# Rope's swapped halves read from the plain projection by half-height VectorE operations

## The chip, the cores and the metric

One core of one Trainium2 chip runs the whole kernel. The metric is the device time of one execution in microseconds, lower is better. Times of the kernel before are from three runs; the rows are from one more execution that was profiled.

## The reference, cut to what matters

The model has two attention layers and two feed-forward layers over 32 sequences of 512 tokens with 256 channels. The change touches the first attention, where 128 of the 256 channels of queries and keys get a rotary embedding:

```python
def _apply_rope(x, cos, sin):
    d = x.shape[-1]
    x1, x2 = (x[..., :d // 2], x[..., d // 2:])
    rot = jnp.concatenate([-x2, x1], axis=-1)
    return x * cos + rot * sin

cq, ckv = _gelu(x @ wq + bq), _gelu(x @ wkv + bkv)
q_c, k_c = cq @ wqc + bqc, ckv @ wkc + bkc
q_r, k_r = x @ wqr + bqr, x @ wkr + bkr
v = (ckv @ wv + bv).reshape(b, s, H, HD).transpose(0, 2, 1, 3)
q_r, k_r = _apply_rope(q_r, cos, sin), _apply_rope(k_r, cos, sin)
q = _gelu(jnp.concatenate([q_c, q_r], axis=-1))   # then split into 16 heads of 16
k = _gelu(jnp.concatenate([k_c, k_r], axis=-1))
scores = jnp.einsum('bhqd,bhkd->bhqk', q, k) * scale   # causal mask, softmax, times v
```

Each head has 16 channels, so heads 0 to 7 come from `q_c` and `k_c` and heads 8 to 15 from `q_r` and `k_r`.

## The kernel before

The engines run one loop over the 32 sequences, each engine its own program, joined by semaphores. Within a sequence all engines pass through the same stages: norm, the first attention's projections, attention(0), its output projection, norm, the experts, norm, the second attention, norm. Channels lie on the 128 partitions and the 512 tokens along a row, so a projection `channels(use, at)` is one PSUM bank of 128 by 512. A product of high precision is three matmuls (high by high, high by low, low by high) for each of the two halves of the 256 input channels: six matmuls for each projection from the normed input.

Seven PSUM banks form a ring. The list `ring_uses` names every use in the order in which TensorE fills them; use n sits in bank n modulo 7. `wait_free` holds TensorE until the use seven places earlier has been read, `freed(use)` is the semaphore by which the reader releases it, and `wait_full`, `wait_read` are the readers' waits.

In the first attention's projections TensorE makes `c` (the input of both latent vectors), then `qc` and `kc`, then `qr`, `qs`, `kr`, `ks`, the values and two "fill" tiles of the last layer's input patterns (`FILL["stack0"]`), and then waits at the head of attention(0) until `stacked[0]` tells that heads 0 to 7 have been loaded. `qs` and `ks` are `qr` and `kr` with the two 64-channel halves swapped: the weights and biases were swapped on the host, so that the swapped half lies on the same partitions as the plain one.

VectorE, in order: it splits `c` into a high and a low part, splits the activated `qc` and `kc` (`split_qk(0, k)`), does rope for q and for k (L744 to L760: plain times cosine plus swapped times signed sine), adds the bias to the values, splits what rope and ScalarE's GELU made (`split_qk(1, k)`), and then takes the row maxima of attention(0)'s scores at L689.

SyncE, in order: `stack(0, 0)` stores the split `qc` and `kc` to memory (L429) and loads them back in the layout of the scores as `q_stack` and `k_stack` (L435, L442); `stack(0, 1)` does the same for rope's heads 8 to 15, which the scores need from the 33rd one on.

Of the kernel before, what the change touches and what calls it, by code (L numbers as in the profile page):

```python
# [10 lines left out]
ALU = mybir.AluOpType  # L11
# [3 lines left out]
P = 128  # L15
# [32 lines left out]
W_QR = _cols(CC * P)  # L48
W_QS = _cols(CC * P)
W_KR = _cols(CC * P)  # L50
W_KS = _cols(CC * P)
# [89 lines left out]
def ring_uses():  # L141

    def attention(layer):
        return [use_of(layer, i) for i in ITEMS[layer] if i[0] != "pv"]

    def norm(n):
        return [("x", n, cc) for cc in range(CC)]

    def fill(place):
        return [("f", n) for n in FILL[place]]  # L150

    uses = fill("start") + norm(0) + [(n,) for n in ("c", "qc", "kc", "qr", "qs", "kr", "ks")]
    uses += [("v", 0, i) for i in range(2)] + fill("stack0")
    uses += attention(0) + [("o", 0, i) for i in range(2)]
    uses += fill("norm1") + norm(1) + [("logits",)]
    for e in range(NEXP):
        uses += [("g", e)] + [("router",)] * (e == 0) + [("u", e)]
        if e == 2:
            uses += fill("router")
        if e:  # L160
            uses += [("d", e - 1, i) for i in range(2)]
    uses += [("d", NEXP - 1, i) for i in range(2)] + [("conv", i) for i in range(2)]
    uses += fill("norm2") + norm(2) + [("qk", hf, n) for hf in range(2) for n in range(2)] + [("v", 1, i) for i in range(2)]
    uses += fill("stack1")
    uses += attention(1) + [("o", 1, i) for i in range(2)]
    uses += fill("norm3") + norm(3)
    return {u: n for n, u in enumerate(uses)}
# [33 lines left out]
def build_layers(nc, top, sem, acts_sum, ident, x, wpack, wff, cpack, rpack, rope, out):  # L201

    with ExitStack() as ctx:
# [7 lines left out]
        cols = sb("cols", [P, C_COLS])  # L211
        rows = sb("rows", [P, R_COLS])
        cos_sin = sb("cos_sin", [P, 2, S])
# [84 lines left out]
        comp = sb("comp", [P, S])  # L298
# [33 lines left out]
        def signal(name, per, step=1):  # L332
            signals.append(Signal(sem(name), per, step))
            return signals[-1]
# [12 lines left out]
        comp_lo_made = signal("comp_lo_made", 1)  # L347
        roped = signal("roped", 2)
        rope_gelu = signal("rope_gelu", 2)
        rope_term = signal("rope_term", 4)  # L350
        qk_hi_made = signal("qk_hi_made", 8)
        qk_lo_made = signal("qk_lo_made", 4)
        q_stored = signal("q_stored", 4, SEM_DMA)
# [22 lines left out]
        def bank(use):  # L376
            return ring[:, USE[use] % BANKS, :]
# [9 lines left out]
        def freed(use):  # L387
            return bank_free[USE[use] % BANKS].sem

        def wait_full(eng, b, use):  # L390

            u = USE[use]
            eng.wait_ge(bank_full[u % BANKS], b * ROUNDS[u % BANKS] + u // BANKS + 1)

        def wait_read(eng, b, use):

            u = USE[use]
            wait_for(eng, bank_free[u % BANKS], b, u // BANKS + 1)

        def wait_for(eng, sig, b, n):  # L400
            eng.wait_ge(sig.sem, sig.after(b, n))
# [227 lines left out]
        def _(dve):  # L629
            for n, s in enumerate(signals):  # L630
                nc.vector.memset(first_step[:, n:n + 1], 0.0).then_inc(s.sem, s.step)
            with dve.Fori(0, B) as b:
# [108 lines left out]
                    wait_read(dve, b, use)  # L741
                    split_qk(0, k)

                for k, (use, swapped, bias) in enumerate(((("qr",), ("qs",), C_BQR), (("kr",), ("ks",), C_BKR))):  # L744
                    wait_full(dve, b, use)
                    nc.vector.scalar_tensor_tensor(out=full[:, 1, k, :], in0=bank(use), scalar=cols[:, bias:bias + 1],
                                                   in1=cos_sin[:, 0, :], op0=ALU.add, op1=ALU.mult)\
                        .then_inc(freed(use), 1)
                    wait_full(dve, b, swapped)
                    if k:  # L750
                        wait_for(dve, roped, b, k)
                    else:
                        wait_for(dve, comp_lo_made, b, 1)
                    nc.vector.scalar_tensor_tensor(out=comp[:, :], in0=bank(swapped),
                                                   scalar=cols[:, bias + 1:bias + 2], in1=cos_sin[:, 1, :],
                                                   op0=ALU.add, op1=ALU.mult).then_inc(freed(swapped), 1)
                    wait_read(dve, b, use)
                    wait_read(dve, b, swapped)
                    nc.vector.tensor_tensor(full[:, 1, k, :], full[:, 1, k, :], comp[:, :], ALU.add)\
                        .then_inc(roped.sem, 1)  # L760
                add_values(0, R_BV0)
# [123 lines left out]
        def _(pe):  # L885
            with pe.Fori(0, B) as b:
# [83 lines left out]
                def fill(tiles):  # L970

                    for n in tiles:
                        use = ("f", n)
                        wait_free(pe, b, use)
                        for cc in range(CC):
                            last = nc.tensor.matmul(bank(use), wf[:, cc, n * P:(n + 1) * P], xt3[:, cc, :],  # L976
                                                    start=cc == 0, stop=cc == CC - 1)
                        last.then_inc(filled(use), 1)
# [57 lines left out]
                for use, at in ((("qc",), W_QC), (("kc",), W_KC)):  # L1036
                    wait_free(pe, b, use)
                    product(bank(use), [weight(at, P)], [(comp_hi[:, :], comp_lo[:, :])]).then_inc(filled(use), 1)
                for use, at in ((("qr",), W_QR), (("qs",), W_QS), (("kr",), W_KR), (("ks",), W_KS)):
                    channels(use, at)  # L1040
                for i in range(2):
                    use = ("v", 0, i)
# [378 lines left out]
```

## Time and profile before

| | us |
|---|---|
| runs | 8611.29, 8647.86, 8653.99 |
| median | 8647.86 |
| span of the profiled execution | 8609.7 |

The span runs from the first to the last instruction of the profiled execution; what the runs' times hold beside it can't be read from the page. A row of the order of time gives the start, the duration, the engine with the line, the operation with output and inputs, and in brackets the idle time of the engine before it with what ended it. SPq is SyncE's queue; its rows are the issues of DMAs, not the transfers. A row of a window gives its length, then the busy time of each engine with the number of instructions, then the mean granted clock of TensorE (1.00 is 2.4 GHz, 0.50 is 1.2 GHz), the mean share of the DMA engines and GB/s.

### The profile page before, as it was taken

The page shows a single profiled execution, that of the slowest core. Times are in us where ns is not written, and L with a number is a line of the kernel's source. Part 1 is how long each engine was busy: PE and PEld are TensorE (multiplying, and loading weights), DVE is VectorE, ACT ScalarE, POOL GpSimd, SP SyncE. Part 2 cuts the span into 40 slices and gives each one's busy share as a digit, 9 for nine tenths or more (in the row PEclk, how much of TensorE's full clock was granted, in tenths as well). Part 3 has the DMA queues.
Part 4 walks back from the last instruction along what each step waited for, and adds up shares of the span by engine and source line. Part 5 has one row for each costly group of instructions (what it writes and reads, how often), then busy time and mean ns, then how long its engine had stood idle before and what let it go on. Part 6 is the DMA issues. An engine that isn't in the chain of part 4 may idle for free. (4 is left out here: it accounts for less than half of the span.)

```text
span 8609.7 us, 106564 instructions
## 1 busy us (share of the span) xinstructions
PE 6802.5 (79%) x34801; PEld 4135.8 (48%) x34801; DVE 5002.5 (58%) x10002; ACT 3311.5 (38%) x7077; POOL 1058.6 (12%) x820
## 2 busy tenths in 40 slices
PE   6888888888878888888888888888888888888512
PEld 4555455555445555454555554455554445555300
DVE  5556556555655655565565556555565655555677
ACT  2443343344434334434433443443444344344300
POOL 2101111110111111011111101111110111111000
PEclk8888898899889889888989898988898888888755
DMA  3122212212221221222122122112112211221203
GB/s 86 32 55 53 50 36 53 54 32 55 53 52 34 53 52 34 55 53 51 35 52 54 32 55 53 46 37 55 49 38 55 53 42 42 55 48 39 74 29 137
DMA packets 265696, 435.19 MB, mean 51 GB/s; under 512 B 27168, under 2 KB 96288, under 8 KB 264480
## 3 DMA queue, kind: packets, MB, share of 16 engines
q1 hardware_dynamic: 248096, 409.76, 20.7%
q10 hardware_dynamic: 16896, 16.78, 0.6%
q8 instruction: 352, 5.77, 0.3%
q14 instruction: 352, 2.88, 0.1%
HBM read 254.46 MB, written 167.77 MB: 49 GB/s over the span
## 5 line engine op out<-in xcount | busy, mean ns | idle before, releaser
L689 DVE TENSOR_REDUCE neg_max<-ring 128x1 f32<-128x512 f32 (+2 forms) x4096 | 2129.7, 581 | 837.3 <-PE ring L938 416.6
L554 ACT ACTIVATE probs<-ring 128x512 f32<-128x512 f32 (+3 forms) x4096 | 1807.8, 528 | 751.2 <-PE ring L952 397.3
L935 PE MATMUL ring<-k_stack,q_stack 126*128 126x512 f32 (+2 forms) x4096 | 1507.2, 471 | 309.7 <-DMA k_stack<-qk_dram 272.1
L935 PEld LDWEIGHTS ring<-k_stack,q_stack 126*128 126x128 f32 x4096 | 882.2, 224 | 927.8 <-issue 459.8
L949 PE MATMUL ring<-q_stack,k_stack 128*128 128x512 f32 (+3 forms) x4096 | 1274.7, 417 | 7.9 <-DMA q_stack<-comp_lo 3.0
L976 PE MATMUL ring<-xt,wf 128*128 128x512 f32 x2048 | 1032.7, 642 | 186.2 <-issue 151.9
L965 PE MATMUL o_bank<-probs,values 128*32 128x512 f32 (+3 forms) x8192 | 925.4, 527 | 20.0 <-ACT probs L554 16.6
L949 PEld LDWEIGHTS ring<-q_stack,k_stack 128*128 128x128 f32 x4096 | 791.3, 200 | 282.0 <-issue 160.0
L470 POOL TENSOR_TENSOR rstd<-var_eps,half_neg 128x4 f32<-128x4 f32 x128 | 130.2, 1017 | 6325.4 <-DVE var_eps L647 6325.4
L518 ACT ACTIVATE ring<-ring 128x512 f32<-128x512 f32 x512 | 298.2, 582 | 1351.3 <-PE ring L976 1350.3
L905 PE MATMUL ring<-xt_hi,wh 128*128 128x512 f32 (+1 forms) x1152 | 538.3, 467 | 201.3 <-DVE xt_lo L658 201.3
L976 PEld LDWEIGHTS ring<-xt,wf 128*128 128x128 f32 x2048 | 394.5, 206 | 559.3 <-issue 512.4
L905 PE MATMUL ring<-wh,qk 128*128 128x256 f32 x1024 | 249.4, 324 | 354.8 <-DVE qk L786 354.8
L905 PE MATMUL ring<-xt_lo,wh 128*128 128x512 f32 (+1 forms) x1152 | 520.4, 452 | 0.0
L905 PE MATMUL ring<-xt_hi,wl 128*128 128x512 f32 (+1 forms) x1152 | 515.4, 447 | 0.0
L938 PE MATMUL ring<-mask_q,identb 128*128 128x128 bf16 x2048 | 507.9, 250 | 0.0
L952 PE MATMUL ring<-mask_k,identb 128*128 128x128 bf16 x2048 | 455.2, 230 | 0.0
L905 PEld LDWEIGHTS ring<-xt_hi,wh 128*128 128x128 f32 (+1 forms) x1152 | 253.3, 220 | 295.8 <-issue 169.4
L905 PEld LDWEIGHTS ring<-wh,qk 128*128 128x128 f32 x1024 | 196.1, 222 | 399.3 <-issue 323.1
L704 DVE RECIPROCAL recips<-ring 128x16 f32<-128x16 f32 x256 | 63.1, 246 | 552.3 <-PE ring L1012 552.3
L695 DVE TENSOR_TENSOR comp_lo<-ring,comp_hi 4x512 fp32r<-4x512 f32 x256 | 172.9, 675 | 286.8 <-ACT comp_hi L544 286.7
L602 ACT ACTIVATE qk<-probs 128x512 fp32r<-128x512 f32 x128 | 80.8, 631 | 627.7 <-DVE probs L782 627.7
(173 smaller groups left out, 8999.4 us busy)
## 6 DMA issues: line engine op xcount, KB each, us to landing
qk_dram<-qk SPq DMA_DIRECT2D x256, 512.0 KB, 3.4
q_stack<-qk_dram SPq DMA_DIRECT2D x768, 128.0 KB, 4.3
k_stack<-qk_dram SPq DMA_DIRECT2D x384, 256.0 KB, 6.7
x_in<-in_x ACTq DMA_DIRECT2D x32, 512.0 KB, 3.5
out<-xr SPq DMA_DIRECT2D x32, 512.0 KB, 2.9
tiles<-out SPq DMA_DIRECT2D x32, 512.0 KB, 8.0
out<-tiles SPq DMA_DIRECT2D x32, 512.0 KB, 7.8
piw<-in_piw_t SPq DMA_DIRECT2D x16, 512.0 KB, 4.8
```

The costliest lines, as they stand in the source:

```text
L470: nc.gpsimd.tensor_tensor(rstd[:, :], var_eps[:, :], half_neg[:, :], ALU.pow)\
L518: nc.scalar.activation(bank(use), bank(use), ACT.Gelu, accum_out=acts_sum[:, n, bass.ds(b, 1)]).then_inc(freed(use), 1)
L554: nc.scalar.activation(probs[:, n % 2, j, q0:S], bank(use)[:, q0:S], ACT.Exp, scale=SCALE)\
L689: nc.vector.tensor_reduce(neg_max[:, hf, hh // 4, qt, hh % 4:hh % 4 + 1], bank(use)[:, 0:keys], AX.X, ALU.max, negate=True).then_inc(freed ...
L695: nc.vector.tensor_tensor(max_lo, bank(use)[0:4, :], max_hi.bitcast(F32), ALU.subtract).then_inc(freed(use), 1)
L905: last = nc.tensor.matmul(dst, l, r, start=n == 0, stop=n == len(terms) - 1)
L935: last = nc.tensor.matmul(bank(use)[:, 0:keys], q_stack[0:SHIFT, hf, hh, qt * P:(qt + 1) * P], k_stack[0:SHIFT, hf, hh // 2, 0:keys], star ...
L938: last = nc.tensor.matmul(bank(use)[:, qt * P:keys], identb[:, :], mask_q[:, :], start=False, stop=True)
L949: last = nc.tensor.matmul(bank(use)[:, q0:S], k_stack[:, hf, hh // 2, kt * P:(kt + 1) * P], q_stack[:, hf, hh, q0:S], start=True, stop=not ...
L952: last = nc.tensor.matmul(bank(use)[:, q0:q0 + P], identb[:, :], mask_k[:, :], start=False, stop=True)
L965: last = nc.tensor.matmul(o_bank[32 * j:32 * j + 32, q0:S], values[:, kt, h * VW:h * VW + 32], probs[:, n % 2, j, q0:S], start=kt == 0, st ...
L976: last = nc.tensor.matmul(bank(use), wf[:, cc, n * P:(n + 1) * P], xt3[:, cc, :], start=cc == 0, stop=cc == CC - 1)
```

## The change

TensorE no longer makes `qs` and `ks`, and the two uses leave the ring's list. The operation that multiplies the swapped half by the sine becomes two operations of 64 partitions each: one reads the upper 64 partitions of the plain projection's bank and writes the lower 64 of `comp`, the other the reverse. The bank is released after the second of them. The first operation of rope, which used to release it, now signals `rope_term`, and the addition waits for that and for the bank's release. The swapped weights are still loaded, though nothing reads them; the swapped biases are still used.

```diff
-    uses = fill("start") + norm(0) + [(n,) for n in ("c", "qc", "kc", "qr", "qs", "kr", "ks")]
+    uses = fill("start") + norm(0) + [(n,) for n in ("c", "qc", "kc", "qr", "kr")]
...
-        rope_term = signal("rope_term", 4)
+        rope_term = signal("rope_term", 2)
...
-                for k, (use, swapped, bias) in enumerate(((("qr",), ("qs",), C_BQR), (("kr",), ("ks",), C_BKR))):
+                halves = slice(0, P // 2), slice(P // 2, P)
+                for k, (use, bias) in enumerate(((("qr",), C_BQR), (("kr",), C_BKR))):
                     wait_full(dve, b, use)
                     nc.vector.scalar_tensor_tensor(out=full[:, 1, k, :], in0=bank(use), scalar=cols[:, bias:bias + 1],
                                                    in1=cos_sin[:, 0, :], op0=ALU.add, op1=ALU.mult)\
-                        .then_inc(freed(use), 1)
-                    wait_full(dve, b, swapped)
+                        .then_inc(rope_term.sem, 1)
                     if k:
                         wait_for(dve, roped, b, k)
                     else:
                         wait_for(dve, comp_lo_made, b, 1)
-                    nc.vector.scalar_tensor_tensor(out=comp[:, :], in0=bank(swapped),
-                                                   scalar=cols[:, bias + 1:bias + 2], in1=cos_sin[:, 1, :],
-                                                   op0=ALU.add, op1=ALU.mult).then_inc(freed(swapped), 1)
+                    for to, of in (halves, halves[::-1]):
+                        last = nc.vector.scalar_tensor_tensor(out=comp[to, :], in0=bank(use)[of, :],
+                                                              scalar=cols[to, bias + 1:bias + 2], in1=cos_sin[to, 1, :],
+                                                              op0=ALU.add, op1=ALU.mult)
+                    last.then_inc(freed(use), 1)
+                    wait_for(dve, rope_term, b, k + 1)
                     wait_read(dve, b, use)
-                    wait_read(dve, b, swapped)
                     nc.vector.tensor_tensor(full[:, 1, k, :], full[:, 1, k, :], comp[:, :], ALU.add)\
                         .then_inc(roped.sem, 1)
...
-                for use, at in ((("qr",), W_QR), (("qs",), W_QS), (("kr",), W_KR), (("ks",), W_KS)):
+                for use, at in ((("qr",), W_QR), (("kr",), W_KR)):
                     channels(use, at)
```

## Rows read from the trace of the kernel before

**Rows 1.** The page's first line and its busy times, with share of the span.

```profile
span 8609.7 us, 106564 instructions
...
PE 6802.5 (79%) x34801; PEld 4135.8 (48%) x34801; DVE 5002.5 (58%) x10002; ACT 3311.5 (38%) x7077; POOL 1058.6 (12%) x820
```

**Rows 2.** Groups by line and shape: count, busy us, mean ns, idle us before, releaser.

```profile
L935 PE MATMUL ring<-k_stack,q_stack 126*128 126x128 f32 x512 | 186.5, 364 | 106.9 <-DMA k_stack<-qk_dram 106.9
...
L695 DVE TENSOR_TENSOR comp_lo<-ring,comp_hi 4x512 fp32r<-4x512 f32 x256 | 172.9, 675 | 286.8 <-ACT comp_hi L544 286.7
...
L754 DVE SCALAR_TENSOR_TENSOR comp<-ring,cols,cos_sin 128x512 f32<-128x512 f32 x64 | 48.1, 752 | 43.7 <-PE ring L905 43.7
```

**Rows 3.** Order of time, TensorE, from `qr` to attention(0) of the 17th sequence.

```profile
4070.13 0.40 PE L905 MATMUL ring<-xt_hi,wh 128*128 128x512 f32 x1
...
4074.75 0.40 PE L905 MATMUL ring<-xt_hi,wl 128*128 128x512 f32 x1
...
4076.40 3.60 PE L976 MATMUL ring<-xt,wf 128*128 128x512 f32 x8
4083.22 0.32 PE L935 MATMUL ring<-k_stack,q_stack 126*128 126x128 f32 x1 [3.22 <-DMA k_stack<-qk_dram]
```

**Rows 4.** Order of time, VectorE, the same stretch.

```profile
4070.29 0.69 DVE L667 TENSOR_TENSOR qk<-full,qk 128x512 fp32r<-128x512 f32 x1
4071.03 0.75 DVE L746 SCALAR_TENSOR_TENSOR full<-ring,cols,cos_sin 128x512 f32<-128x512 f32 x1
4072.42 0.75 DVE L754 SCALAR_TENSOR_TENSOR comp<-ring,cols,cos_sin 128x512 f32<-128x512 f32 x1 [0.64 <-PE ring L905]
4073.21 0.69 DVE L759 TENSOR_TENSOR full<-full,comp 128x512 f32<-128x512 f32 x1
4073.82 0.74 DVE L746 SCALAR_TENSOR_TENSOR full<-ring,cols,cos_sin 128x512 f32<-128x512 f32 x1
...
4076.14 0.69 DVE L759 TENSOR_TENSOR full<-full,comp 128x512 f32<-128x512 f32 x1
...
4083.65 0.67 DVE L689 TENSOR_REDUCE neg_max<-ring 128x1 f32<-128x128 f32 x2 [3.37 <-PE ring L938]
```

**Rows 5.** Order of time, SyncE's DMA issues, the same stretch.

```profile
4075.40 1.37 SPq L442 DMA_DIRECT2D k_stack<-qk_dram  x3
4079.25 1.44 SPq L429 DMA_DIRECT2D qk_dram<-qk  x2
```

**Rows 6.** Window: the six microseconds ahead of the first score.

```profile
4077.20:4083.20 6.00, 2.80 (x7) 0.95 (x5) 3.02 (x7) 1.67 (x5) 0.00 (x0) 1.00 1.07 228
```

**Rows 7.** Waits: who waited for what, total us, times, longest us.

```profile
PE ring L976 <- issue: 151.9, 31, 5.2
...
DVE stats L635 <- issue: 111.3, 31, 3.8
```

**Rows 8.** Order of time, TensorE, first scores of attention(0) in three other sequences.

```profile
1824.93 0.47 PE L935 MATMUL ring<-k_stack,q_stack 126*128 126x128 f32 x1 [4.13 <-DMA k_stack<-qk_dram]
...
2074.09 0.32 PE L935 MATMUL ring<-k_stack,q_stack 126*128 126x128 f32 x1 [2.24 <-DMA k_stack<-qk_dram]
...
5344.97 0.47 PE L935 MATMUL ring<-k_stack,q_stack 126*128 126x128 f32 x1 [4.87 <-DMA k_stack<-qk_dram]
```

**Rows 9.** Windows: first score to out projection, five of 32 sequences; sum over 32.

```profile
1824.93:1888.15 63.22, 61.27 (x446) 38.51 (x447) 34.10 (x79) 31.57 (x79) 0.00 (x0) 0.95 0.19 37
2074.09:2134.69 60.60, 58.40 (x446) 36.68 (x447) 33.37 (x78) 31.56 (x79) 0.00 (x0) 1.00 0.19 38
...
4083.22:4148.50 65.28, 63.31 (x446) 39.42 (x447) 34.23 (x78) 31.56 (x79) 0.00 (x0) 0.92 0.18 36
...
5344.97:5409.34 64.37, 62.42 (x446) 39.35 (x447) 34.28 (x78) 31.56 (x79) 0.00 (x0) 0.93 0.18 36
5595.83:5662.64 66.81, 64.84 (x446) 40.60 (x447) 34.28 (x78) 31.44 (x79) 0.00 (x0) 0.90 0.18 34
...
sum 2058.70, PE 1994.09 PEld 1248.13 DVE 1089.45 ACT 1009.68 POOL 0.00; mean PE 62.32 PEld 39.00 DVE 34.05 ACT 31.55 POOL 0.00
```

## The prediction

> **What bounds the kernel now.** I read the page's span and its list of engines first, then the groups by line and shape, then the order of time of one of the 32 sequences, engine by engine, and last the waits and windows of the whole attention. The span is 8609.7 us, and no engine is busy for all of it [rows 1], so what a change is worth depends on the wait that ends last at its place. The order of time on TensorE [rows 3] shows the place. After the matmuls of `qc` and `kc` come the 24 of `qr`, `qs`, `kr`, `ks` (six each, the last at 4074.75), then 12 short ones of the values and eight of two fills, which end at 4080.00 (4076.40 + 3.60). Then TensorE waits 3.22 us, until a DMA has filled `k_stack`, and only then does the first score of attention(0) start at 4083.22. Over all sequences this wait is 106.9 us, or 3.34 us each [rows 2].
>
> What does that DMA wait for? Its issue is at 4075.40 [rows 5], and it loads what VectorE's split of `qk` wrote, the last part of it at 4070.29 [rows 4], ahead of the first operation of rope at 4071.03. That split uses `qc` and `kc`, which TensorE made ahead of `qr`. So neither the dropped matmuls nor rope's operations stand between the input and the start of attention(0). VectorE is not late either: its first maximum comes at 4083.65, after 3.37 us of idle time that a score ended [rows 4].
>
> **TensorE: 12 matmuls go.** From 4070.13 to 4074.75 there are 21 matmuls of this kind, 20 steps in 4.62 us [rows 3], so 0.231 us a step. The last 12 of the 24 that run at this pace are gone in effect: 12 x 0.231 = 2.77 us a sequence, 89 us in 32, or 1.0% of the span. All of it stands in front of the wait for `k_stack`, so the wait grows from 3.34 to some 6.1 us and the first score stays where it is. What covers the edit is the load of the stacks; without that cover the 2.77 us would be a gain. The 0.40 us of one matmul in those rows is no step, because matmuls overlap. PSUM costs nothing: a bank of the ring is still taken again seven uses later, and `qr` and `kr`, freed one operation later than now, are taken again by scores, which start some 10 us after that.
>
> **VectorE: two full-height operations become four of half height.** A half-height operation works on 64 partitions and 512 columns. The trace has none, but height alone shortens nothing: 4 partitions by 512 take 675 ns at L695 [rows 2], 128 by 512 take 0.69 us at L759 [rows 4]. I take the 752 ns of the full-height one, L754, for each half [rows 2]. What the engine pays is the step from start to start. A dependent pair takes 0.79 (4072.42 to 4073.21), one without dependence 0.61 for an operation of 0.69 (4073.21 to 4073.82) [rows 4], so I estimate 0.67 for one of 0.75. The two added operations cost 2 x 0.67 = 1.34 us a sequence. What goes is rope's wait for `qs` and `ks`: 43.7 us in 32 sequences, 1.37 each [rows 2]; `kr` now comes where `qs` came, over a microsecond before it is needed. From the start at 4071.03 the last addition comes after 0.67 + 0.67 + 0.79 + 0.61 + 0.67 + 0.67 + 0.79 = 4.87, at 4075.90 in place of 4076.14 [rows 4]. Rope ends 0.24 us earlier here. The new wait for `rope_term` stands behind two later operations and is over when it is reached; behind it on VectorE are the values, the second split and the maxima, which have the 3.37 us.
>
> In the rows above every step between two operations without dependence is taken as overlapped. The Trainium skill, VectorE: DVE Perf Modes, section on two Vector instructions with no wait between them, says that an instruction whose inputs or output start in another group of 32 partitions than those before it is held until the earlier ones have finished. By it the four halves would each step by about 0.79 and rope would end 0.24 us later than now in place of 0.24 earlier; no row here shows such an operation, and the 3.37 us of slack cover either.
>
> A half that reads one set of partitions and writes the other isn't in the trace at all. Its bounds are 0.67 and, as a guess of mine at twice the full-height operation, 1.50 us. At 1.50 VectorE ends 4 x 0.83 - 0.24 = 3.1 us later, still inside the 3.37 us. I take 0.67, the nearest row.
>
> **The DMAs move little.** The second stack's stores, issued at 4079.25 after the second split [rows 5], follow rope, so they move by about a quarter of a microsecond either way. The DMA engines are full in the wait, share 1.07 in its six microseconds [rows 6], so an earlier store can delay the end of the first stack's loads, by at most half of that: 0.12 x 32 = 4 us. Later stores would gain as little. I take zero.
>
> **Code loading.** TensorE and VectorE lose time at the head of each pass of the loop to no cause that the profile shows ("issue"): 151.9 and 111.3 us in 31 passes, longest 5.2 and 3.8 [rows 7]. The mean is 4.9 and 3.6, so passes differ from it by some 0.3 us, 10 us in all. The head of the loop stays as it is; I take zero and keep 10 us either way.
>
> **The clock is the one price.** A longer wait has a cost that the busy times don't show. Take attention(0) from its first score to the first sum with its output projection. Where TensorE had waited 2.24 us, the clock stayed at full (2.4 GHz) and this stretch took 60.60 us. Where it had waited 3.22, the clock fell to its lower level (1.2 GHz) for a part, the mean granted clock was 0.92, and it took 65.28 [rows 3, 8, 9]. A granted mean of 0.92 over 65.28 us is 65.28 x 0.08 x 2 = 10.4 us at half speed, so one of those costs 4.68 / 10.4 = 0.45 us. Over all 32 sequences the stretch has a mean of 2058.70 / 32 = 64.33 [rows 9], near the lowered cases: most sequences already pay.
>
> After the change each sequence waits some 6 us, longer than the waits of [rows 8], and I expect the few that now keep full clock to lose it. The nearest rows are the longer waits: 4.87 us with 64.37, 4.13 with 63.22 [rows 8, 9]. So a longer wait doesn't by itself keep the clock down for longer inside the stretch: 0.93 over 64.37 us is 9.0 us at half speed, against the 10.4 above. The longest stretch of all took 66.81 [rows 9]. I take 65.0, between 64.37 and 65.28: 0.67 us a sequence more than now, 32 x 0.67 = 21 us. Bounds are every sequence at 63.22 (32 x -1.11 = -36 us) and every one at 66.81 (32 x 2.48 = +79 us).
>
> The Trainium skill, TensorE: Matmul & The Clock Gate, section on HAM oscillation, says that a loop whose waits for a DMA are long enough has its clock lowered in each pass and starts the next stretch slow. The rows agree for waits of 3.22 us and more, and not for 2.24. It speaks against this change, since work that is taken out ahead of such a wait makes the wait longer.
>
> **Sum.** Nothing gained on TensorE's path (89 us taken out, all of it turned into waiting), nothing on VectorE's, 21 us for the clock: 8609.7 + 21 = 8631 us of span. The median of the runs, 8647.86, is 38 us above the profiled span, and the runs spread from 8611.29 to 8653.99. If the fastest run was like the profiled one, only 1.6 us lie around the span, and the median run was slower inside it; part of that may be the same lowered stretches, which then have less to lose. I put 12 of the 21 us on the median: 8660 us, 0.14% more.
>
> **Rivals.**
> 1. *The clock costs more* (slower). The longer idle time leaves the clock low through more of the scores. The point from which it decides is 0.5% of 8648, 43 us or 1.35 us a sequence, so a mean stretch of 65.7. At 66.81 throughout the time would be 8727. For it: the 66.81 row. Against it: the 4.87 us wait has 64.37. Chance 0.12.
> 2. *The halves are dear* (slower). Crossing partitions costs so much that VectorE is late for the first maximum. That needs a step above 0.67 + (3.37 + 0.24) / 4 = 1.57 us; at 3.0 us it is 4 x 1.43 = 5.7 us a sequence, 183 us, and 8830. Nothing in the profile speaks for it. Chance 0.04.
> 3. *TensorE's time counts after all* (faster). If the load that ends the wait hung on the dropped matmuls by a queue that I don't see, the 2.77 us would come off: 8559. The issue times [rows 5] speak against it. Chance 0.05.
> 4. *The clock comes back sooner*: all stretches like that of the 4.13 us wait, -36 us, 8612. Some lowered stretches of now would become shorter. Chance 0.17, nearly all of it within 0.5%.
>
> The forecast has 0.62. About 0.5%, or 43 us, is what a measurement of this kernel can tell from no change. Faster by more than that: rival 3 and a small tail of rival 4, 0.07. Slower: rivals 1 and 2, 0.16. Same: 0.77. The range from 8606 to 8705 holds rival 4, the forecast with the bounds of code loading, and the nearer half of rival 1; rivals 2, 3 and the far part of 1 are left out.
>
> **What would show it.** In the changed kernel's profile the wait of the first score for `k_stack` should be near 6 us in place of 3.34, with the first score at the same distance from the split of `qk`; the half-height operations near 0.75 us each, VectorE's rope without idle time for TensorE, and the first maximum still waiting for TensorE by over 3 us. Every attention(0) should start at half clock, and its stretch should have a mean near 65.0. The prediction is wrong if the loads land earlier or later by over a microsecond, if the halves take over 1.57 us, or if the mean stretch moves by over 1.35 us.

## The result and the profile after

| | before | after |
|---|---|---|
| median of the runs, us | 8642.84 (4 runs) | 8681.70 (4 runs) |
| ratio, 95% interval | | 1.0062 [1.0046, 1.0078] |
| span of the profiled execution, us | 8609.7 | 8694.3 |

The changed kernel is 39 us slower by the medians, 0.45%; by the ratio of the runs it is 0.62%. The forecast was +12 us on the median, the range held the time, and the sign was the forecast's; but by the ratio the size lies beyond half a per cent, which had a chance of 0.16.

The first view is the page's span and engines after, to be held against [rows 1].

```profile
span 8694.3 us, 105668 instructions
...
PE 6789.6 (78%) x34417; PEld 4114.8 (47%) x34417; DVE 5061.9 (58%) x10066; ACT 3303.8 (38%) x7077; POOL 1056.4 (12%) x820
```

TensorE lost 384 matmuls, 12 in each of 32 sequences, but only 13 us of busy time (6802.5 to 6789.6), where twelve matmuls fewer should take some 89 us off. The rest of its matmuls took longer, and the mean granted clock of the whole execution fell from 0.871 to 0.858. VectorE gained 64 instructions and 59 us.

The groups by line and shape, after: the first score of each sequence with its wait, and the half-height operations (count, busy us, mean ns, idle us before).

```profile
L937 PE MATMUL ring<-k_stack,q_stack 126*128 126x128 f32 x512 | 192.8, 377 | 192.2 <-DMA k_stack<-qk_dram 192.2
...
L755 DVE SCALAR_TENSOR_TENSOR comp<-ring,cols,cos_sin 64x512 f32<-64x512 f32 x128 | 96.0, 750 | 3.0
```

The wait for `k_stack` is 192.2 / 32 = 6.01 us in place of 3.34 [rows 2], and a half-height operation takes 750 ns, as much as the full-height one (752).

The order of time after, of the same sequence as [rows 3] to [rows 5]: TensorE from the last matmul of `kr` to the first score, then VectorE's rope and first maximum, then SyncE's issues.

```profile
4113.16 0.40 PE L907 MATMUL ring<-xt_hi,wl 128*128 128x512 f32 x1
...
4114.81 3.60 PE L978 MATMUL ring<-xt,wf 128*128 128x512 f32 x8
4124.72 0.47 PE L937 MATMUL ring<-k_stack,q_stack 126*128 126x128 f32 x1 [6.31 <-DMA k_stack<-qk_dram]
```

```profile
4111.68 0.69 DVE L667 TENSOR_TENSOR qk<-full,qk 128x512 fp32r<-128x512 f32 x1
4112.29 0.75 DVE L747 SCALAR_TENSOR_TENSOR full<-ring,cols,cos_sin 128x512 f32<-128x512 f32 x1
4113.07 1.51 DVE L755 SCALAR_TENSOR_TENSOR comp<-ring,cols,cos_sin 64x512 f32<-64x512 f32 x2
4114.69 0.69 DVE L761 TENSOR_TENSOR full<-full,comp 128x512 f32<-128x512 f32 x1
4115.30 0.74 DVE L747 SCALAR_TENSOR_TENSOR full<-ring,cols,cos_sin 128x512 f32<-128x512 f32 x1
...
4117.62 0.69 DVE L761 TENSOR_TENSOR full<-full,comp 128x512 f32<-128x512 f32 x1
...
4125.36 0.29 DVE L689 TENSOR_REDUCE neg_max<-ring 128x1 f32<-128x128 f32 x1 [3.60 <-PE ring L940]
```

```profile
4116.79 1.37 SPq L442 DMA_DIRECT2D k_stack<-qk_dram  x3
...
4120.73 1.44 SPq L429 DMA_DIRECT2D qk_dram<-qk  x2
```

From the last operation of the split of `qk` the load is issued after 5.11 us (4111.68 to 4116.79), before as after, and the first score comes after 13.04 in place of 12.93. So in this sequence nothing that TensorE dropped brought the start of attention(0) forward.

Two stretches of the sequence did grow. The first is the one of [rows 9], from the first score of attention(0) to the first sum with its output projection: three of its 32 windows after, and the sum over all 32 (length, busy times, then TensorE's granted clock).

```profile
1327.50:1391.85 64.35, 62.39 (x447) 39.47 (x448) 34.29 (x79) 31.51 (x79) 0.00 (x0) 0.93 0.19 36
...
2605.16:2667.43 62.27, 60.30 (x447) 38.02 (x448) 33.89 (x78) 31.50 (x79) 0.00 (x0) 0.97 0.20 39
...
4124.72:4191.60 66.88, 64.90 (x447) 40.66 (x448) 34.29 (x79) 31.51 (x79) 0.00 (x0) 0.90 0.17 34
...
sum 2087.62, PE 2024.75 PEld 1273.02 DVE 1096.52 ACT 1008.13 POOL 0.00; mean PE 63.27 PEld 39.78 DVE 34.27 ACT 31.50 POOL 0.00
```

The sum is 28.9 us above that of before, the mean 65.24 in place of 64.33; no sequence stays at full clock, where three of 32 did.

The second stands in none of the prediction's rows: the end of the *second* attention, from the last score of attention(1) to the first sum with its output projection. One of 32 windows and the sum, before:

```profile
2006.67:2033.13 26.46, 24.28 (x148) 11.59 (x147) 6.24 (x14) 20.78 (x40) 0.00 (x0) 1.00 0.01 2
...
sum 847.06, PE 777.33 PEld 370.88 DVE 199.62 ACT 665.18 POOL 0.00; mean PE 24.29 PEld 11.59 DVE 6.24 ACT 20.79 POOL 0.00
```

and two of 32 and the sum after:

```profile
2023.85:2050.59 26.74, 24.32 (x148) 11.61 (x147) 6.23 (x13) 20.79 (x40) 0.00 (x0) 1.00 0.01 2
2278.92:2307.38 28.46, 26.03 (x148) 12.51 (x147) 6.24 (x14) 20.80 (x40) 0.00 (x0) 0.94 0.01 2
...
sum 875.42, PE 798.51 PEld 382.18 DVE 199.56 ACT 665.79 POOL 0.00; mean PE 24.95 PEld 11.94 DVE 6.24 ACT 20.81 POOL 0.00
```

Before, all 32 take 26.45 to 26.49 us at clock 1.00. After, the instructions are the same, but 20 sequences take some 26.7 us at full clock and 12 take 28.4 at 0.94. That is 28.4 us more, as much as in the first stretch, in a part of the kernel that the diff does not touch.

### The profile page after: what moved, and what is told of

It is laid out like the page before. It is cut to its first block and busy times, and to the rows that moved or that the text cites. A ratio compares the mean times of both kernels' runs of the same rounds, so it can differ in the third digit from the quotient of the medians.

```text
span 8694.3 us, 105668 instructions
## 1 busy us (share of the span) xinstructions
PE 6789.6 (78%) x34417; PEld 4114.8 (47%) x34417; DVE 5061.9 (58%) x10066; ACT 3303.8 (38%) x7077; POOL 1056.4 (12%) x820
## 5 line engine op out<-in xcount | busy, mean ns | idle before, releaser
L937 PE MATMUL ring<-k_stack,q_stack 126*128 126x512 f32 (+2 forms) x4096 | 1533.5, 477 | 395.5 <-DMA k_stack<-qk_dram 357.3
L937 PEld LDWEIGHTS ring<-k_stack,q_stack 126*128 126x128 f32 x4096 | 900.9, 228 | 1015.8 <-DMA k_stack<-qk_dram 410.3
L978 PE MATMUL ring<-xt,wf 128*128 128x512 f32 x2048 | 1056.5, 655 | 180.9 <-issue 150.2
L907 PE MATMUL ring<-xt_hi,wh 128*128 128x512 f32 (+1 forms) x1024 | 499.0, 487 | 206.7 <-DVE xt_lo L658 206.7
L907 PE MATMUL ring<-xt_lo,wh 128*128 128x512 f32 (+1 forms) x1024 | 478.4, 467 | 0.0
L907 PE MATMUL ring<-xt_hi,wl 128*128 128x512 f32 (+1 forms) x1024 | 472.5, 461 | 0.0
L907 PEld LDWEIGHTS ring<-xt_hi,wh 128*128 128x128 f32 (+1 forms) x1024 | 233.8, 228 | 294.7 <-DVE xt_lo L658 162.1
```

Source lines behind the costliest of these rows:

```text
L907: last = nc.tensor.matmul(dst, l, r, start=n == 0, stop=n == len(terms) - 1)
L937: last = nc.tensor.matmul(bank(use)[:, 0:keys], q_stack[0:SHIFT, hf, hh, qt * P:(qt + 1) * P], k_stack[0:SHIFT, hf, hh // 2, 0:keys], star ...
```

## The experiments

The theories by name. *The clock*: the longer wait at the head of attention(0) lowers it in every sequence, and nothing else matters. *The halves*: the crossing operations on VectorE cost time. *The ring*: two uses fewer in the list of PSUM banks put every later tile two banks back, and some wait elsewhere comes out differently. Before, the list has 339 uses, 3 modulo 7; after, 337, 1 modulo 7. Ratios are to the kernel before on the same chip. Each diff is against the changed kernel, unless the kernel before is named.

**All of TensorE's work kept** (`keep_pe_halves`). VectorE does the change's halves, TensorE still makes `qs` and `ks`, which nothing reads.

```diff
-    uses = ... [(n,) for n in ("c", "qc", "kc", "qr", "kr")]
+    uses = ... [(n,) for n in ("c", "qc", "kc", "qr", "qs", "kr", "ks")]
...
                     for to, of in (halves, halves[::-1]):
+                        if to is halves[1]:
+                            last.then_inc(freed(unread), 1)
...
-                for use, at in ((("qr",), W_QR), (("kr",), W_KR)):
+                for use, at in ((("qr",), W_QR), (("qs",), W_QS), (("kr",), W_KR), (("ks",), W_KS)):
```

> The changed kernel, but TensorE still makes qs and ks, which nobody reads; VectorE reads the swapped half from qr and kr by the two half-height operations, as in the change. So VectorE's part of the change alone. Theory A (the longer wait of TensorE lowers the clock at the head of attention(0)): the wait for k_stack is back near 3.3 us, a few sequences keep full clock, the stretch from the first score to the out projection has a mean near 64.3 us, and the time is that of the kernel before, 8643 us, within 0.3%. Rival B (VectorE's halves cost the time): as slow as the changed kernel, 8682 us or above, with VectorE late for the first maximum. Rival C (fewer uses in the ring of PSUM banks, and with them other waits and another place of the code, cost the time in later stages): as before, since the ring has its old length here.

8614.1 us, ratio 1.0000 [0.9986, 1.0014]. Its group of first scores:

```profile
L939 PE MATMUL ring<-k_stack,q_stack 126*128 126x128 f32 x512 | 187.2, 366 | 114.6 <-DMA k_stack<-qk_dram 114.6
```

The wait is 3.58 us, near that of before, and both stretches are as before (sums 2061.76 and 847.16). The halves cost nothing that can be measured; the loss comes from what TensorE dropped.

**TensorE's work dropped, its uses kept** (`drop_pe_tiny`). As the last one, but `qs` and `ks` are one matmul of eight columns each, so that the ring stays at 339.

```diff
+                    if use[0][1] == "s":
+                        wait_free(pe, b, use)
+                        nc.tensor.matmul(bank(use)[:, 0:8], wh[:, at:at + P], xt_hi[:, 0, 0:8], start=True, stop=True)\
+                            .then_inc(filled(use), 1)
+                    else:
+                        channels(use, at)
```

> As the run that keeps qs and ks, but each of the two is one matmul of 8 columns in place of six of 512; nobody reads them. The ring of banks keeps its old length, so every later use sits in the bank that it had before, and TensorE's work is as short as in the changed kernel. Theory A: wait near 6 us, every sequence starts attention(0) at half clock, stretch near 65.2 us in place of 64.3, some 0.9 us x 32 = 28 us more than before: 8671 us. Rival C: the stages behind attention(0), above all the tail of attention(1), which takes 0.9 us more a sequence in the changed kernel's profile, go back to the times of before; if they carry the whole loss, 8643 us. By A and C together: 8671 us, with the tail of attention(1) back at 26.5 us.

8641.17 us, ratio 1.0026 [1.0013, 1.0039]. The two sums of windows, attention(0)'s stretch and then the end of attention(1):

```profile
sum 2089.69, PE 2027.40 PEld 1269.65 DVE 1095.94 ACT 1008.88 POOL 0.00; mean PE 63.36 PEld 39.68 DVE 34.25 ACT 31.53 POOL 0.00
...
sum 847.07, PE 777.34 PEld 370.89 DVE 199.56 ACT 665.18 POOL 0.00; mean PE 24.29 PEld 11.59 DVE 6.24 ACT 20.79 POOL 0.00
```

The first stretch is as long as after the change (mean 65.30), with a wait of 6.11 us; the second is exactly as before. So the clock's part alone is 0.26%, 19 us on the medians (8641.17 against 8622.37 beside it), and the second stretch goes with the number of uses. The clock's price agrees: by the clock's records in the trace the lower level takes 10.47 us of the first stretch in the mean, in place of 8.24 before, and 2.23 us at the prediction's 0.45 are 1.0 us; the stretch is 0.97 us longer.

**The full-height operation without the swap** (`drop_pe_full_height`). This kernel leaves the swap of the halves in rope out; TensorE and the ring are as after the change.

```diff
-                    for to, of in (halves, halves[::-1]):
-                        last = nc.vector.scalar_tensor_tensor(out=comp[to, :], in0=bank(use)[of, :],
...
+                    nc.vector.scalar_tensor_tensor(out=comp[:, :], in0=bank(use), scalar=cols[:, bias + 1:bias + 2],
+                                                   in1=cos_sin[:, 1, :], op0=ALU.add, op1=ALU.mult)\
+                        .then_inc(freed(use), 1)
```

> The changed kernel with the two half-height operations replaced by one of full height that reads the plain projection without swapping its halves; the swap of rope is left out. So TensorE's part of the change without VectorE's added operations. Theory A and rival C: the time of the changed kernel, 8682 us within 0.3%, since VectorE's end has over 3 us of slack. Rival B: the time of before or below, 8643 us.

8658.79 us, ratio 1.0044 [1.0029, 1.0059], with a wait of 203.6 / 32 = 6.36 us and an end of attention(1) of 26.98 us in the mean. Rope takes 3.56 us in the mean, 5.34 after the change, and nothing comes of it. Its first three operations:

```profile
4102.15 0.75 DVE L746 SCALAR_TENSOR_TENSOR full<-ring,cols,cos_sin 128x512 f32<-128x512 f32 x1 [0.69 <-PE ring L904]
4102.82 0.74 DVE L753 SCALAR_TENSOR_TENSOR comp<-ring,cols,cos_sin 128x512 f32<-128x512 f32 x1
4103.66 0.69 DVE L758 TENSOR_TENSOR full<-full,comp 128x512 f32<-128x512 f32 x1
```

The interval overlaps the change's, so a small part for the halves isn't excluded by this run alone; `keep_pe_halves` leaves at most 0.14%.

**The ring turned in the kernel before** (`turn_ring_before`). Five placeholder uses of two eight-column matmuls each are added behind `ks`, so the list has 344 uses, like 337 one more than a multiple of seven. No work is dropped.

```diff
-    uses = ... [(n,) for n in ("c", "qc", "kc", "qr", "qs", "kr", "ks")]
+    uses = ... [(n,) for n in ("c", "qc", "kc", "qr", "qs", "kr", "ks", "u0", "u1", "u2", "u3", "u4")]
...
+                for n in range(5):
+                    use = (f"u{n}",)
+                    wait_free(pe, b, use)
+                    for told in (filled(use), freed(use)):
+                        nc.tensor.matmul(bank(use)[:, 0:8], wh[:, W_QS:W_QS + P], xt_hi[:, 0, 0:8], start=True, stop=True)\
+                            .then_inc(told, 1)
```

> The kernel before with five placeholder uses in the ring of banks behind ks, each two matmuls of 8 columns that nobody reads (some 1 us of TensorE in front of the wait for k_stack). The ring then has 344 uses in place of 339; modulo 7 that is the 337 of the changed kernel, and each later use sits in the bank that it has there. Theory C (the ring's turn costs time in the tail of attention(1)): from the last score of attention(1) to the first sum with its output projection at least 26.7 us in every sequence, as in the changed kernel, in place of 26.5, over 28 us where the clock falls there, though qs, ks and full-height rope are all there. Rival D (what counts there is the place of the code or the time at which the stage is reached): 26.5 us as before. In time: by C 8630 to 8650 us beside the 8622 of before; by D 8622 within 0.15%.

8642.8 us, ratio 1.0018 [1.0005, 1.0031]. Windows of the end of attention(1), two of 32 and the sum:

```profile
2026.11:2052.82 26.71, 24.32 (x148) 11.61 (x147) 6.24 (x14) 20.78 (x40) 0.00 (x0) 1.00 0.01 2
...
2530.66:2559.05 28.39, 26.00 (x148) 12.49 (x147) 6.24 (x13) 20.77 (x40) 0.00 (x0) 0.94 0.01 2
...
sum 871.46, PE 794.98 PEld 380.32 DVE 199.53 ACT 665.29 POOL 0.00; mean PE 24.84 PEld 11.88 DVE 6.24 ACT 20.79 POOL 0.00
```

The two lengths of the changed kernel, 26.7 and 28.4, appear in a kernel that has none of the change but the ring's turn. The first stretch stays as before (sum 2057.72). The order of time shows where the steady quarter of a microsecond arises, at two places: ScalarE's copy of `heads` out of `o_bank`, and VectorE's last product `xh` with the load of the transposes that take it; before,

```profile
2027.16 0.60 ACT L561 ACTIVATE heads<-o_bank 128x512 f32<-128x512 f32 x1 [1.19 <-PE o_bank L965]
...
2028.80 0.42 DVE L707 TENSOR_TENSOR xh<-ring,recips 128x256 f32<-128x256 f32 x1
2029.30 0.42 PEld L1021 LDWEIGHTS ring<-ident,xh 128*128 128x128 f32 x4 [1.06 <-issue]
```

after,

```profile
2044.44 0.60 ACT L561 ACTIVATE heads<-o_bank 128x512 f32<-128x512 f32 x1 [1.26 <-PE o_bank L967]
...
2046.08 0.42 DVE L707 TENSOR_TENSOR xh<-ring,recips 128x256 f32<-128x256 f32 x1
2046.76 0.42 PEld L1023 LDWEIGHTS ring<-ident,xh 128*128 128x128 f32 x4 [1.25 <-issue]
```

and with the ring turned:

```profile
2046.69 0.60 ACT L561 ACTIVATE heads<-o_bank 128x512 f32<-128x512 f32 x1 [1.27 <-PE o_bank L965]
...
2048.33 0.42 DVE L707 TENSOR_TENSOR xh<-ring,recips 128x256 f32<-128x256 f32 x1
2048.98 0.42 PEld L1021 LDWEIGHTS ring<-ident,xh 128*128 128x128 f32 x4 [1.22 <-issue]
```

From the start of `xh` to the load it is 0.50 us before, and 0.68 and 0.65 in the other two (median of 32 sequences 0.66 in both); ScalarE's wait ahead of `heads` grows by 0.07 to 0.08 us. Together that is nearly all of the difference between the usual lengths, 26.47 and some 26.7. In the trace's records of the sequencers (not counted as busy) a wait on a semaphore and an arithmetic instruction on a register stand in the first gap in every sequence of the two slower kernels, and an arithmetic instruction just ahead of `heads`; before and in `drop_pe_tiny` there are none at either place. So the ring's waits come out with more instructions here. The other kernels of this document sort in the same way: in the six profiles with 339 uses every end takes 26.45 to 26.49 us, in the six with 337 or 344 none takes less than 26.69. Which property of the turn does it (the bank itself, or how many uses a bank has in one pass) was not taken apart. That the slightly longer idle time is also what lets the clock fall in some sequences fits the rows (the 28.4 us windows have 0.94, and no sequence before fell), but it was not tried by itself.

**The change measured again** (`change_again`), unaltered, beside another 11 runs of before.

> The changed kernel once more, beside runs of the kernel before on the same chip. If the two causes are the whole of it (the clock at the head of attention(0), 0.26% in the run with tiny placeholders, and the turned ring, 0.18% in the run that turns it alone), the ratio is their sum, 1.0044, and not 1.0062.

8662.54 us against 8611.49, ratio 1.0065 [1.0048, 1.0083]; span 8649.4. It is the ratio of the first time again, and not the 1.0044 of the two causes added. The two sums, attention(0)'s stretch and the end of attention(1):

```profile
sum 2079.46, PE 2016.89 PEld 1268.04 DVE 1096.54 ACT 1008.22 POOL 0.00; mean PE 63.03 PEld 39.63 DVE 34.27 ACT 31.51 POOL 0.00
...
sum 868.25, PE 791.37 PEld 378.37 DVE 199.56 ACT 665.03 POOL 0.00; mean PE 24.73 PEld 11.82 DVE 6.24 ACT 20.78 POOL 0.00
```

Here the stretch has +20.8 us and the end of attention(1) +21.2. The first is what I had forecast to a microsecond; the second is the part that I had put at nothing.

**Fills moved into the wait.** The kernel has 16 fill tiles that may stand at several places (`FILL_PLACES`). Five runs put more of them in front of the first score, to see whether the wait's length is what costs, and whether the time can be had back. The first three have the change:

```diff
# fills_into_wait
-FILL_PLACES = (... ("stack0", 2), ("max0", 1), ("end0", 1), ...
+FILL_PLACES = (... ("stack0", 4), ("max0", 0), ("end0", 0), ...
# stack1_fills_into_wait, and stack1_fills_tiny (uses of qs and ks kept as in drop_pe_tiny)
-FILL_PLACES = (... ("stack0", 2), ... ("stack1", 2), ...
+FILL_PLACES = (... ("stack0", 4), ... ("stack1", 0), ...
```

> The changed kernel with the two fill tiles of attention(0) (one among the first scores, one at its end) moved ahead of it, so that four fills stand in front of the wait for k_stack in place of two. A fill is four matmuls of 0.43 us, 1.72 us. Theory A: the wait shrinks from 6.0 to about 2.5 us, most sequences keep full clock at the head of attention(0), and the stretch to the out projection falls from 65.2 to about 60.8 us less what the fills took in it, up to 3.4 us: by 4 to 7 us a sequence, 130 to 220 us, so 8460 to 8550 us. Without the clock as a cause: the fills' own time alone, up to 3.4 us a sequence, 110 us, so 8570 us or above, with a granted clock in the stretch as low as now.

> The changed kernel with the two fills that stand ahead of attention(1) moved into the wait of attention(0), four there in place of two; the fill among the first scores of attention(0) and the one at its end stay. TensorE waits 5.2 us ahead of attention(1) already, with the clock lowered, so taking 3.4 us of work from there should cost nothing. Theory A: the wait for k_stack falls from 6.0 to about 2.5 us; sequences that keep full clock have a stretch of 60.6 us, the others get the clock back as now, mean about 63, so 2 us x 32 = 70 us under the changed kernel: 8580 to 8610 us. Without the clock as a cause: the fills only change place, 8660 us as the changed kernel.

> The same move of two fills, with qs and ks as one matmul of 8 columns each, so that the ring keeps its 339 uses and attention(1) the banks of before. Theory A and C together: the gain of the moved fills, and the tail of attention(1) at 26.5 us, some 20 us below the run with the moved fills alone: 8560 to 8590 us.

| | ratio | wait, us | stretch, mean us | at full clock |
|---|---|---|---|---|
| before | 1 | 3.34 | 64.33 | 3 of 32 |
| change | 1.0062 | 6.01 | 65.24 | 0 |
| `fills_into_wait` | 1.0018 [1.0008, 1.0028] | 3.01 | 64.02 | 0 |
| `stack1_fills_into_wait` | 1.0015 [1.0002, 1.0029] | 3.06 | 64.33 | 2 |
| `stack1_fills_tiny` | 1.0003 [0.9991, 1.0016] | 2.70 | 64.28 | 2 |

All three win back most of the change's loss (the third keeps the uses as well, so it has no loss to the ring), and all three missed what I expected, which was a gain over before: a wait of some 3 us still lowers the clock in nearly every sequence. Over the twelve profiles of this document the clock was at its lower level at the first score or within 3 us behind it after every one of the 229 waits of 3 us or more, and after one of the 52 below 1.5 us. `fills_into_wait` taught something more. Its stretch holds two fill tiles less, 3.6 us of work, yet it is only 1.2 us shorter than after the change. Windows of the first 16 us of one sequence, with the clock at the third place from the end, after the change and here:

```profile
1327.50:1343.50 16.00, 15.75 (x73) 10.62 (x73) 12.54 (x29) 2.56 (x4) 0.00 (x0) 0.73 0.72 139
```

```profile
4356.64:4372.64 16.00, 15.92 (x72) 11.15 (x73) 13.11 (x31) 1.99 (x3) 0.00 (x0) 0.61 0.74 138
```

A granted mean of 0.73 is 16 x 0.27 x 2 = 8.6 us at 1.2 GHz, 0.61 is 12.5 us. The waits in front of the two differ, 6.07 us and 3.63. The nearer neighbour is `stack1_fills_into_wait`, which also has four fills in the wait and keeps the one among the scores in its old place; behind a wait of 3.71 us:

```profile
6882.39:6898.39 16.00, 15.83 (x72) 10.45 (x72) 12.27 (x29) 2.56 (x4) 0.00 (x0) 0.72 0.68 137
```

That is 9.0 us. In the sequences whose first score comes at the lower level, this level lasts on from there, by the clock's records, for 6.1 to 11.9 us in `stack1_fills_into_wait` (17 sequences) and 8.1 to 11.9 us after the change (31 of 32, one has 4.0), but 12.1 to 13.1 us in `fills_into_wait` (16). The run of matmuls that I had moved out of the way was also what brought the clock back.

The last two go further: the kernel before with one fill moved from the place ahead of attention(1) (`stack1`) to the one ahead of attention(0) (`stack0`), and the change with five fills in the wait (and the uses of `qs`, `ks` kept).

```diff
# stack1_fill_before
-FILL_PLACES = (... ("stack0", 2), ... ("stack1", 2), ...
+FILL_PLACES = (... ("stack0", 3), ... ("stack1", 1), ...
# fills_full_clock_tiny
+FILL_PLACES = (... ("stack0", 5), ... ("stack1", 0), ("max1", 0), ...
```

> The kernel before with one of the two fills ahead of attention(1) moved into the wait of attention(0), three there in place of two. Theory A: the wait falls from 3.3 to about 1.6 us, nearly all sequences keep full clock, the stretch falls from 64.3 to about 61.5 us: 90 us off, some 8535 us. Without the clock as a cause: 8622 us as before.

> The change with the ring at its old length (qs and ks one matmul of 8 columns each) and three fills moved into the wait of attention(0), the two ahead of attention(1) and the one among its first scores, so five there in place of two. The wait falls from 6.0 to 6.0 - 3 x 1.72 = 0.8 us. Theory A: nearly all sequences keep full clock, the stretch falls to about 61 us and the time to that of the kernel before with one fill moved, 8526 us, within 0.4%: the change itself neither adds nor takes time once the wait is filled. If the shorter work of TensorE is worth something once the clock holds, the time is below 8500 us.

`stack1_fill_before`: 8525.7 us, ratio 0.9886 [0.9861, 0.9911]. Its group of first scores, and the sum of attention(0)'s stretch:

```profile
L935 PE MATMUL ring<-k_stack,q_stack 126*128 126x128 f32 x512 | 174.1, 340 | 46.8 <-DMA k_stack<-qk_dram 46.8
```

```profile
sum 1964.42, PE 1884.44 PEld 1186.26 DVE 1071.15 ACT 1005.53 POOL 0.00; mean PE 58.89 PEld 37.07 DVE 33.47 ACT 31.42 POOL 0.00
```

`fills_full_clock_tiny`: 8489.7 us, ratio 0.9864 [0.9846, 0.9882]; the same two views:

```profile
L939 PE MATMUL ring<-k_stack,q_stack 126*128 126x128 f32 x512 | 173.8, 339 | 22.8 <-DMA k_stack<-qk_dram 22.8
```

```profile
sum 1953.19, PE 1881.27 PEld 1182.86 DVE 1069.39 ACT 1014.49 POOL 0.00; mean PE 58.79 PEld 36.96 DVE 33.42 ACT 31.70 POOL 0.00
```

With a mean wait of 1.46 us 23 of 32 sequences keep full clock through the whole stretch (mean 61.39 us), with 0.71 us 27 do (61.04). Moving one tile in the kernel before is worth over 90 us, and both kernels are faster than the two compared here. The second lies under the 8500 us that I had named as a sign that the shorter work counts, but the kernel before ran 12 us faster beside it than beside the first, and the intervals of the two overlap; so whether the change adds anything, once its wait is filled, is open.

## Why the prediction was right, and where it failed

**TensorE, the wait and the loads: right.** Twelve matmuls of 0.231 us were to turn into a wait of 6.1 us with the first score in its place. The wait is 6.01 us, the score 0.11 us later. The rival that TensorE's time counts is out: of the 89 us at most 11 came off ahead of the first score (18.89 us from the GELU of `c` in the mean in `change_again`, 19.11 in the first profile, 19.22 before).

**VectorE: harmless, as said, but the steps were mis-sized.** The half-height operation takes 750 ns, as taken from L754. The steps are longer than in my sum: from the first operation of rope to the first half it is 0.78 us (4112.29 to 4113.07) where I had 0.67, and from there over both halves to the addition 1.62 where I had 0.67 + 0.79 = 1.46. Rope takes 5.33 us from its first start to its last addition (4112.29 to 4117.62), against 4.87 in my sum and 5.11 in [rows 4]. Counted from the split it ends 0.09 us later than before, not 0.24 earlier. The rule of the Trainium skill, VectorE: DVE Perf Modes, section on two Vector instructions with no wait between them, that an instruction starting at other partitions than those before it is held, gave 5.35 by the same rows; the trace agrees with the rule, not with my choice. In `drop_pe_full_height`, where no operation crosses, the step from the first operation to the second is the 0.67 us that I had taken (4102.15 to 4102.82). The first maximum still waits 3.60 us for TensorE, so nothing came of it, and `keep_pe_halves` with 1.0000 rules out the rival of the dear halves.

**The clock at the head of attention(0): right in the main.** Forecast were a mean stretch of 65.0 us and +21 us in all, with no sequence left at full clock; measured are 65.24 and 64.98 in the two profiles, +28.9 and +20.8 us, and none at full clock; the first score comes at the lower level in all 32 sequences, in 9 before. One step of it did not hold, that a longer wait doesn't by itself keep the clock down for longer inside the stretch: where the clock fell at all, the lower level took 9.1 us of the stretch before, and 10.3 and 9.8 after. In the first profile that is about half of the 28.9 us; the three sequences that lost full clock (some 60.7 us before) are the other half. The Trainium skill, TensorE: Matmul & The Clock Gate, section on HAM oscillation, describes a loop that waits for a DMA in each pass and starts its next stretch at the lower clock; the traces agree: with a mean wait of 6.01 us no sequence keeps full clock, with 0.71 us 27 of 32 do.

**From the span to the median: too low.** I put 12 of the 21 us on the median, on the guess that slower runs had less to lose. `drop_pe_tiny`, which has the clock's part alone, lost 19 us on medians. The whole 21 would have been the better term.

**"PSUM costs nothing": the step that failed.** I asked only whether the dropped uses make anyone wait for a bank near the change, seven uses on. The ring is one list for the whole sequence, and every later tile moved by two banks; the price that I had put at nothing is 28.4 and 21.2 us at the end of attention(1) in the two profiles of the change. `turn_ring_before` shows the price without the change, 1.0018, and `drop_pe_tiny` shows the end of attention(1) unharmed when the count stays. A second place looks alike: from VectorE's hidden product of the second of the four experts to its addition of `heads` to `xr`, the first 31 sequences take 524.67 us in sum before and 522.44 in `drop_pe_tiny`, but 535.07 after, 533.96 in `change_again` and 535.93 in `turn_ring_before`, some 10 us more with the turned ring. The difference lies behind the last expert's hidden product, where every sequence takes 7.02 to 7.04 us in the first two kernels and 7.31 or more in the other three. But there the ring alone doesn't decide: `drop_pe_full_height`, which has the changed kernel's ring, takes 7.01 to 7.04 us in 27 of 32 sequences. What made this stretch longer stays open. That the measured time still lies in the forecast's range is partly luck: the room up to 8705 us had been left for a dearer clock.

**Does it add up?** In `change_again` the three stretches make 20.8 + 21.2 + 9.3 = 51.3 us, 0.60% of the span before, against a ratio of 1.0065 [1.0048, 1.0083]. Its own profile is 39.7 us longer; most of the difference lies ahead of the first score, the 18.89 us from the GELU of `c` in place of 19.22, of which the other profile of the same kernel shows a third (19.11). In that first profile of the change the three make 28.9 + 28.4 + 10.4 = 67.7 of 84.6 us. By the ratios, the clock's 0.26% and the ring's 0.18% make 0.44%, and their two intervals, taken together, reach 0.62%; the ring's part is the less certain, since the placeholders of `turn_ring_before` also shorten the wait, from 3.34 to 2.34 us, which may give something back. By the ratios some 0.2% has no cause that is shown.

## What to carry to other kernels

Work taken out in front of a wait that ends by a DMA earned nothing here, and cost time by the clock of what follows; ask what else could fill that wait, which here was worth 1.1% to 1.4%. Price such fills at both places, since the one that is moved away may have been what brought the clock back there. When uses are added to or dropped from a ring of buffers, read every stage behind the edit as well, or keep the count the same modulo the ring's length.

## What the runs showed that I had not expected

A kernel whose busy instructions are unchanged over a stretch ran it at two lengths, 26.7 and 28.4 us, after a shift of its banks, through a gap of 0.50 us that became 0.65 to 0.69 and a wait that grew by 0.07 to 0.08. Of the lowered clock, how soon it came back depended on what TensorE did meanwhile: behind waits alike, 6.1 to 11.9 us from the first score with a fill among the scores, 12.1 to 13.1 without it. And a VectorE operation on 64 of 128 partitions takes the time of a whole one (750 against 752 ns) and, across partitions, a longer step (0.78 us against 0.67 without the crossing).
